# Spreading x over the partition quadrants with ScalarE and GpSimd copies in a dense 8192 x 8192 aggregation

### Which function is being tuned?

```python
# x: (8192, 64) f32, adj: (8192, 8192) f32, u: (8192, 64) f32
keep = (u >= 0.1).astype(x.dtype)
x_drop = x * keep / (1.0 - 0.1)
y = x + adj @ x_drop
m = mean(y, axis=-1); v = var(y, axis=-1)
out = (y - m) / sqrt(v + 1e-5)
```

### What does the change do?

The four selection matmuls of a step, the selection matrix and the four PSUM banks they wrote are gone. `x_rep` now holds, in each partition quadrant and for each shift 0 to 3, the quadrant of x that lies so many quadrants further on. GpSimd writes shift 0 (one copy of 128 partitions), ScalarE writes shifts 1, 2 and 3 (four, two and four copies of 32 or 64 partitions). PE picks its weights by shift. The order of ScalarE's and GpSimd's programs, and the waits in them, are changed to match.

```diff
@@ -80,7 +80,6 @@
         x_sb = sb("x_sb", [P, PIECES, PIECE])
         keep = sb("keep", [P, PIECES, PIECE], mybir.dt.float8e4)
         x_rep = sb("x_rep", [P, STEPS, Q, PIECE])
-        sel = sb("sel", [P, P])
         fold = sb("fold", [P, D])
         sums = u_in[:, 0:2, :].rearrange("p i f -> p (i f)")
         h = sb("h", [P, SPAN])
@@ -90,8 +89,7 @@
         neg_half = sb("neg_half", [P, TILES])
         rstd = sb("rstd", [P, TILES])
         acc = [psum(f"acc{i}", [P, 512]) for i in range(Q)]
-        spread = [psum(f"spread{i}", [P, 512]) for i in range(Q)]
-        agg = spread[0:2]
+        agg = [psum(f"agg{i}", [P, 512]) for i in range(HALVES)]
 
         adj_loaded = [sem(f"adj_loaded{i}") for i in range(RING)]
         columns_loaded = {(n, a, i): sem(f"columns_loaded{n}_{a}_{i}")
@@ -99,9 +97,9 @@
         last_loaded = [sem(f"last_loaded{i}") for i in range(len(LAST_PIECES))]
         x_loaded = [sem(f"x_loaded{i}") for i in range(PIECES)]
         x_kept = sem("x_kept")
-        spread_ready = sem("spread_ready")
         x_next_ready = [sem(f"x_next_ready{i}") for i in range(STEPS)]
-        x_rep_ready = [sem(f"x_rep_ready{i}") for i in range(STEPS)]
+        x_rep_by_act = [sem(f"x_rep_by_act{i}") for i in range(STEPS)]
+        x_rep_by_pool = [sem(f"x_rep_by_pool{i}") for i in range(STEPS)]
         turned = [sem(f"turned{q}") for q in range(Q)]
         quarter_used = sem("quarter_used")
         sums_copied = sem("sums_copied")
@@ -136,6 +134,19 @@
 
         def piece_cols(q, lo, hi):
             return slice((q % E * HB + lo) * B * E, (q % E * HB + hi) * B * E)
+
+        SHIFTS = {0: ((0, 0, P),), 2: ((0, 2 * B, 2 * B), (2 * B, 0, 2 * B)),
+                  1: tuple((r * B, (r + 1) % Q * B, B) for r in range(Q)),
+                  3: tuple((r * B, (r + 3) % Q * B, B) for r in range(Q))}
+
+        def spread_copies(s, shift):
+
+            for to, at, rows in SHIFTS[shift]:
+                yield x_rep[to:to + rows, s % STEPS, shift, :], x_next[at:at + rows, s % STEPS, :]
+
+        def used_before(s):
+
+            return (s // STEPS - 1) * Q + (s % STEPS + 1) * E
 
         def halves_h(b):
             return h[:, b * RH * D:(b + 1) * RH * D]
@@ -196,14 +207,14 @@
         def _(act):
             act.sem_inc(sums_copied, Q)
 
-            def copy_spread(s):
-
-                act.wait_ge(spread_ready, s + 1)
+            def spread(s):
+                act.wait_ge(x_next_ready[s % STEPS], s // STEPS + 1)
                 if s >= STEPS:
-                    act.wait_ge(quarter_used, (s // STEPS - 1) * Q + (s % STEPS + 1) * E)
-                for q in range(Q):
-                    last = nc.scalar.activation(x_rep[:, s % STEPS, q, :], spread[q][:, :], COPY)
-                last.then_inc(x_rep_ready[s % STEPS], 2)
+                    act.wait_ge(quarter_used, used_before(s))
+                for shift in (1, 2, 3):
+                    for to, at in spread_copies(s, shift):
+                        last = nc.scalar.activation(to, at, COPY)
+                last.then_inc(x_rep_by_act[s % STEPS], 1)
 
             def sums_of(q):
                 return sums[:, :].rearrange("f (n q r) -> f q n r", q=Q, r=B)[:, q]
@@ -215,14 +226,16 @@
                 for q in range(Q):
                     nc.scalar.activation(sums_of(q), acc[q][:, 0:COLS].rearrange("f (n r) -> f n r", r=B), COPY).then_inc(sums_copied, 1)
 
-            copy_spread(0)
+            spread(0)
+            spread(1)
             for g in range(G):
                 for c in range(C):
-                    for s in (1, 2):
-                        if g * C + c < LC or s == 1:
-                            copy_spread((g * C + c) * STEPS + s)
-                if g < G - 1:
-                    copy_sums(g)
+                    n = g * C + c
+                    if n < LC:
+                        spread((n + 1) * STEPS)
+                        if c == C - 1:
+                            copy_sums(g)
+                        spread((n + 1) * STEPS + 1)
             act.wait_ge(agg_ready, 2 * (G - 1))
             act.wait_ge(quarter_used, G * C * Q + len(LAST_PIECES) - Q)
             for q in range(2):
@@ -334,18 +347,12 @@
 
         @block.tensor
         def _(pe):
-            def spread_step(step):
-                for q in range(Q):
-                    part = slice(q * B, (q + 1) * B)
-                    last = nc.tensor.matmul(spread[q][:, :], sel[part, :], x_next[part, step, :], start=True, stop=True)
-                last.then_inc(spread_ready, 1)
-
             def product(step, block, e, r, moving, start, stop):
                 half = block % 2
                 part = slice(r * B, (r + 1) * B)
                 w, kq = divmod(block, Q)
                 col = (w * E + e) * D
-                return nc.tensor.matmul(acc[r][half * D:(half + 1) * D, 0:COLS], x_rep[part, step, kq, col:col + D],
+                return nc.tensor.matmul(acc[r][half * D:(half + 1) * D, 0:COLS], x_rep[part, step, (kq - r) % Q, col:col + D],
                                         moving[part], start=start, stop=stop)
 
             def products(q, blocks, start=False, stop=False):
@@ -372,15 +379,13 @@
                     last = nc.tensor.matmul(agg[b][:, k * D:(k + 1) * D], sums[:, n * P:(n + 1) * P], fold[:, :], start=True, stop=True)
                 last.then_inc(agg_ready, 1)
 
-            pe.wait_ge(const_ready, 2)
-            pe.wait_ge(x_next_ready[0], 2)
-            spread_step(0)
             with pe.Fori(0, LC) as n:
                 done = pe.snap((n + 1) * 2)
-                ahead = pe.snap((n + 2) * 2)
+                spreads = pe.snap(n + 1)
                 c = pe.snap(n % C)
                 pe.wait_ge(turned[0], done)
-                pe.wait_ge(x_rep_ready[0], done)
+                pe.wait_ge(x_rep_by_act[0], spreads)
+                pe.wait_ge(x_rep_by_pool[0], spreads)
                 with pe.If(c == 0):
 
                     pe.wait_ge(sums_copied, (n // C + 1) * Q)
@@ -388,22 +393,17 @@
                 with pe.Else():
                     products(0, range(2))
                 products(0, range(2, BLOCKS)).then_inc(quarter_used, 1)
-                pe.wait_ge(x_next_ready[1], done)
-
-                pe.wait_ge(h_ready, ((n + C - 1) // C + 1) * HALVES)
-                spread_step(1)
                 pe.wait_ge(turned[1], done)
                 products(1, range(BLOCKS)).then_inc(quarter_used, 1)
-                pe.wait_ge(x_next_ready[0], ahead)
-                pe.wait_ge(x_rep_ready[1], done)
-                spread_step(0)
+                pe.wait_ge(x_rep_by_act[1], spreads)
+                pe.wait_ge(x_rep_by_pool[1], spreads)
                 pe.wait_ge(turned[2], done)
                 products(2, range(BLOCKS)).then_inc(quarter_used, 1)
                 with pe.If(c == 0):
                     with pe.If(n > 0):
 
-                        pe.wait_ge(const_ready, 3)
-                        pe.wait_ge(x_rep_ready[0], ahead)
+                        pe.wait_ge(const_ready, 1)
+                        pe.wait_ge(h_ready, (n // C + 1) * HALVES)
                         fold_group(0)
                         fold_group(1)
                 pe.wait_ge(turned[3], done)
@@ -412,16 +412,17 @@
                     products(3, range(BLOCKS - 2, BLOCKS), stop=True).then_inc(quarter_used, 1)
                 with pe.Else():
                     products(3, range(BLOCKS - 2, BLOCKS)).then_inc(quarter_used, 1)
-            pe.wait_ge(x_rep_ready[0], CHUNKS * 2)
+            pe.wait_ge(x_rep_by_act[0], CHUNKS)
+            pe.wait_ge(x_rep_by_pool[0], CHUNKS)
             contract_last(0)
-            pe.wait_ge(x_next_ready[1], CHUNKS * 2)
-            spread_step(1)
             contract_last(1)
-            pe.wait_ge(x_rep_ready[1], CHUNKS * 2)
+            pe.wait_ge(x_rep_by_act[1], CHUNKS)
+            pe.wait_ge(x_rep_by_pool[1], CHUNKS)
             for j in range(2, len(LAST_PIECES)):
                 contract_last(j)
             pe.wait_ge(sums_copied, G * Q + 2)
             pe.wait_ge(sums_added, 2)
+            pe.wait_ge(h_ready, (G + 1) * HALVES)
             fold_group(0)
             fold_group(1)
 
@@ -431,9 +432,19 @@
 
                 pool.wait_ge(x_kept, min(s, PIECES - 1) + 1)
                 if s >= STEPS:
-                    pool.wait_ge(spread_ready, s - STEPS + 1)
+                    pool.wait_ge(x_rep_by_act[s % STEPS], s // STEPS)
+                    pool.wait_ge(x_rep_by_pool[s % STEPS], s // STEPS)
                 nc.gpsimd.tensor_tensor(x_next[:, s % STEPS, :], keep[:, s % PIECES, :], x_sb[:, s % PIECES, :],
-                                        ALU.mult).then_inc(x_next_ready[s % STEPS], 2)
+                                        ALU.mult).then_inc(x_next_ready[s % STEPS], 1)
+
+            def spread(s):
+                pool.wait_ge(x_next_ready[s % STEPS], s // STEPS + 1)
+                if s >= STEPS:
+                    pool.wait_ge(quarter_used, used_before(s))
```

(27 more changed lines are left out.)

### What did one profiled run look like?

The page is one execution under the profiler, slowest core; times in us unless marked ns, Lnnn a source line. Parts: engine busy times, 40 slices in busy tenths (PEclk is TensorE's granted clock), DMA queues, the critical chain, the costliest instruction groups (busy, mean ns, idle before and its releaser), DMA issues.

```text
span 689.2 us, 35796 instructions
## 1 busy us (share of the span) xinstructions
PE 575.7 (84%) x17024; PEld 420.2 (61%) x17024; DVE 592.9 (86%) x432; ACT 142.7 (21%) x287; POOL 119.1 (17%) x129
## 2 busy tenths in 40 slices
PE   1097699898989979898989989799778989889995
PEld 0055476576666756575656766577555757657775
DVE  0577789999889998979899998889988998899994
ACT  1021122311122221122222112322212122212220
POOL 4022111110311131011411004111311014101211
PEclk9999989999999989899989999999999999999998
DMA  8999999999999999999999999999999999999970
GB/s 324 401 407 376 395 417 410 421 419 407 423 422 422 422 422 419 417 412 416 386 423 422 417 425 421 424 420 421 418 421 422 423 421 422 421 402 410 396 278 17
DMA packets 44323, 274.95 MB, mean 399 GB/s; under 512 B 1616, under 2 KB 6224, under 8 KB 14608
## 3 DMA queue, kind: packets, MB, share of 16 engines
q1 hardware_dynamic: 42512, 269.62, 95.5%
q0 software_dynamic: 1520, 4.98, 1.9%
q10 hardware_dynamic: 272, 0.13, 0.1%
HBM read 272.63 MB, written 2.10 MB: 399 GB/s over the span
## 4 chain that ended last, share of the span: by engine, by line
DMA 41%; PE 33%; DVE 15%; issue 8%; POOL 1%; SPq 0%; POOLq 0%; DVEq 0%; ACT 0%
DMA adj_in<-adj 38%; PE acc L348 28%; DVE adj_t L252 14%; PE spread L340 4%; DMA x_sb<-x 4%; PE spread L372 2%; DVE stats L272 1%; POOL u_in L150 0%; POOL x_next L435 0%; DVE mean_var L277 0%; POOL x_sb L151 0%; DVEq L246 0%; POOLq L66 0%; POOL rstd L441 0%; SPq L151 0%
## 5 line engine op out<-in xcount | busy, mean ns | idle before, releaser
L252 DVE STREAM_TRANSPOSE adj_t<-adj_in 128x2048 f32<-128x2048 f32 x248 | 551.7, 2280 | 69.4 <-PE acc L348 37.8
L348 PE MATMUL acc<-adj_t,x_rep 32*64 32x256 f32 x16384 | 495.6, 392 | 99.6 <-DVE adj_t L252 91.3
L348 PEld LDWEIGHTS acc<-adj_t,x_rep 32*64 32x64 f32 x16384 | 385.1, 137 | 227.6 <-issue 149.9
L205 ACT ACTIVATE x_rep<-spread 128x512 f32<-128x512 f32 x256 | 132.2, 603 | 491.3 <-PE spread L340 491.3
L435 POOL TENSOR_TENSOR x_next<-keep,x_sb 128x512 f32<-128x512 fp8e4 x64 | 70.9, 1108 | 535.6 <-PE spread L340 502.3
L340 PE MATMUL spread<-x_next,sel 32*128 32x512 f32 x512 | 73.9, 647 | 6.4 <-POOL x_next L435 6.4
L340 PEld LDWEIGHTS spread<-x_next,sel 32*128 32x128 f32 x512 | 20.2, 184 | 30.6 <-issue 30.6
L441 POOL TENSOR_TENSOR rstd<-var_eps,neg_half 128x4 f32<-128x4 f32 x16 | 16.2, 1022 | 26.5 <-DVE var_eps L282 26.5
L261 DVE STREAM_TRANSPOSE adj_t<-adj_in 128x2048 f32<-128x2048 f32 (+1 forms) x10 | 17.7, 1845 | 0.0
L372 PEld LDWEIGHTS spread<-fold,u_in 128*128 128x128 f32 x128 | 14.9, 191 | 4.1 <-issue 2.7
L236 DVE TENSOR_SCALAR keep<-u_in 128x512 fp8e4<-128x512 f32 x8 | 3.2, 415 | 16.0 <-DMA x_sb<-x 16.0
(11 more groups left out here) (15 smaller groups left out, 9.4 us busy)
## 6 DMA issues: line engine op xcount, KB each, us to landing
adj_in<-adj SPq DMA_DIRECT2D x58, 4096.0 KB, 16.8
adj_in<-adj SPq DMA_DIRECT2D x8, 2048.0 KB, 15.3
adj_in<-adj SPq DMA_DIRECT2D x6, 1024.0 KB, 14.5
adj_in<-adj SPq DMA_DIRECT2D x4, 512.0 KB, 11.1
out<-h POOLq DMA_DIRECT2D x7, 256.0 KB, 7.2
u_in<-u POOLq DMA_DIRECT2D x6, 256.0 KB, 9.3
x_sb<-x POOLq DMA_DIRECT2D x6, 256.0 KB, 11.0
u_in<-u SPq DMA_DIRECT2D x2, 256.0 KB, 3.3
```

The costliest lines, as they stand in the source:

```text
L205: last = nc.scalar.activation(x_rep[:, s % STEPS, q, :], spread[q][:, :], COPY)
L252: nc.vector.transpose(dst[:, i], src).then_inc(turned[q], 1)
L348: return nc.tensor.matmul(acc[r][half * D:(half + 1) * D, 0:COLS], x_rep[part, step, kq, col:col + D], moving[part], start=start, stop=stop)
```

### How fast was the old version?

| | |
|---|---|
| median of 3 runs | 688.74 us (687.97 to 689.27) |
| profiled execution | 690.98 us, span 689.2 us, granted PE clock 0.956 |
| PE busy | 575.7 us (84%) |
| VectorE busy | 592.9 us (86%) |
| ScalarE busy | 142.7 us (21%) |
| GpSimd busy | 119.1 us (17%) |
| bytes moved | 274.95 MB, mean 399 GB/s |

### What was expected?

The prediction took the adjacency stream, about 420 GB/s without headroom, to set the pace. It summed 688.7 + 12 of empty queue - 3.5 of PE relief - 1.5 of dips = 695.7 us, range 687 to 704.

### What happened to the run time?

Change in run time: +1.4%.

The changed kernel takes 700.37 us (median, 698.55 to 702.50) against 689.0 us for the kernel before in the same comparison: ratio 1.0144, 95% interval 1.0113 to 1.0175, which is 9.9 us more at 689.0 us. (The two medians lie 11.4 us apart and the spans of the two profiled executions 8.5 us; where nothing else is said, differences go by the ratio.) The profiled execution took 699.46 us with a span of 697.7 us and a granted PE clock of 0.899.

A forecast was written before the change was run, and what follows sets the result against it.

The forecast's parts named there:

- PE's relief: In PE's unbroken final stretch: three or four removed 1.07 us spreads of selection matmuls give back about 3.5 us.
- the loads of pieces 4 and 5: At the start, GpSimd issues these u and x loads behind its second-step copy, some 16 us later than 42.73 us.
- its fourth transpose: VectorE stalls before this transpose, which leads to releasing a ring slot; adjacency data already asked for covers part of it.
- the second pair: One chunk later, the next loads wait likewise for PE's chunk to end at 77.9 us; VectorE resumed at 81.51 before.
- the first stall: VectorE waiting on the late first loads at the start leaves the adjacency queue empty for an estimated 5 us.
- 7 us for the second: VectorE's stall a chunk later leaves the adjacency queue empty for an estimated 7 us.
- dips in the rate: Slow slices of the adjacency stream, such as those at 386 and 405 GB/s, give back 1.5 us.
- ScalarE's ten copies a step: On ScalarE, ten copies instead of four at 603 ns, 6.0 us a step, fit beside about 7 us of PE work.
- GpSimd's copy: On GpSimd, one added copy a step, estimated at 1.1 us, not binding in the steady state.
- The rival on the other side: Late u and x pieces land quickly, the ring covers the stalls, only PE's relief stays: 684 us; chance of faster 0.17.

### Why was the prediction right, and which terms were mis-sized?

**The main cause.** The kernel got 9.9 us slower because the change put GpSimd's second-step copy, which waits for PE to finish a whole chunk, ahead of the loads of u and x in GpSimd's program. The copies themselves are not the cause. With the selection matmuls kept and only those loads held back in the same way, the kernel took 703.64 us, 13.7 us more than before. With the copies kept and the loads issued at once, it took 683.51 us, 7.0 us less than before. With the copies, the loads at once and dummy matmuls (nobody reads their result) that give PE its old load, it took 689.22 us, the time of the kernel before (ratio 0.9994): beside PE's relief, the copies and the issue of the loads earlier than before changed, taken together, nothing that shows.

**The order of the steps.** The prediction said that the loads of pieces 4 and 5 would move from 42.73 us to about 58 to 60 us, behind PE's work on the first chunk; they moved to 60.24 us. It said that VectorE would then stall before its fourth transpose, so that a ring slot is released late and the queue empties; VectorE idled 11.03 and 10.94 us, and the DMA share fell to 0.82 from 43 to 129 us. The direction and the chain held. For the second pair it took PE's end of the next chunk, 77.9 us, from the trace before, and did not shift it by the first stall: PE ended that chunk at 85 us, and the pair went out at 85.71.

**The size of the loss was too small.** The prediction gave 5 us of empty queue for the first stall and 7 us for the second, 12 in all. The core moved 331 instead of 401 GB/s from 43 to 129 us, 6.0 MB less, which is 14 us at 419 GB/s: about 7 us up to 86 us and about 8 behind it. So the first stall was the term set too low, at 5 us. With only the second pair of loads left as late as after the change, 4.4 MB were missing (350 GB/s), which is 10.5 us, and the kernel took 5.2 us more than before; its first pair still went out 3.6 us later than in the kernel before.

**What was given back.** The prediction took 3.5 us for PE's relief at the end and 1.5 us for dips in the rate, 5 in all. Measured: 14 us of queue lost, 9.9 us of time, so about 4.5 us given back. The two profiled executions, whose spans differ by 8.5 us, give about 6 us and show where it lies. Two-microsecond stretches of the end, before and then after (length, busy us of PE, PE loads, VectorE, ScalarE and GpSimd, granted PE clock, DMA share, GB/s):

```profile
665.00:667.00 2.00, 2.00 (x64) 1.11 (x47) 2.00 (x2) 0.00 (x0) 0.00 (x0) 1.00 1.10 344
667.00:669.00 2.00, 1.02 (x11) 0.20 (x6) 2.00 (x2) 1.50 (x4) 0.00 (x0) 1.00 0.27 89
```

```profile
679.00:681.00 2.00, 2.00 (x88) 2.00 (x76) 2.00 (x2) 0.00 (x0) 0.00 (x0) 1.00 0.84 274
681.00:683.00 2.00, 2.00 (x80) 1.49 (x72) 2.00 (x3) 0.00 (x0) 0.00 (x0) 1.00 0.13 38
```

By an estimate from these rows, the last load to the end of the span took about 21.8 us before and 17.0 us after, 4.8 us less where 3.5 were predicted. The dips gave about what was put on them: 418 and 419 GB/s from 129 to 645 us differ by 0.5 MB, 1.2 us, though the rates are rounded to 1 GB/s and the figure is as rough.

That the relief is PE's was tried: with loads at once and two dummy matmuls a step, together 1.13 us, back on PE, 683.51 became 689.22 us, the time of the kernel before. The table sets the time of each kernel against the queue time that it lost or won from 43 to 129 us (its rate against 401 GB/s, times 86 us, at 419 GB/s). The kernels with PE's load lightened come out 3 to 5 us under what the queue alone would give, those with PE's old load within about 1 us of it.

| kernel | GB/s | queue time, us | time by the ratio, us | difference, us |
|---|---|---|---|---|
| the change | 331 | +14.4 | +9.9 | -4.5 |
| copies, both pairs of loads earlier | 371 | +6.2 | +3.4 | -2.8 |
| copies, first pair earlier | 350 | +10.5 | +5.2 | -5.3 |
| copies, loads at once | 413 | -2.5 | -7.0 | -4.5 |
| selection matmuls, loads late | 329 | +14.8 | +13.7 | -1.1 |
| copies, both pairs earlier, dummy matmuls | 354 | +9.6 | +8.9 | -0.7 |
| copies, loads at once, dummy matmuls | 408 | -1.4 | -0.4 | +1.0 |

**Costs of the copies.** ScalarE's ten copies a step were costed at 603 ns each and took 628 ns, 6.4 us a step, which fitted in the time of two quarters of PE (3.7 us each). GpSimd's copy was put at 1.1 us and took 0.61 us. Neither bound the steady state. The Trainium skill, "Perfetto Trace Analysis", section "Optimizing Scalar/DVE Operations", gives ScalarE about 93 ns of access overhead per instruction on SBUF and 51 ns on PSUM; the copies from SBUF did take longer than those from PSUM, by 25 ns, though they also differ in shape (32 or 64 partitions against 128). The same section warns that GpSimd and VectorE share an SBUF read port, so that moving work from one of the two to the other may not help. Here GpSimd got 36 us more of work, not taken from VectorE, and VectorE's transposes took 2,280 ns before and 2,283 ns after, so this case shows no price of a shared port.

**The rival on the other side.** It said that the late pieces would land quickly on a draining queue, the ring would cover the stalls, and 684 us would remain. The first half is what happened to pieces 4 and 5: they landed 3.9 us after the last issue, against 13.3 us before (pieces 6 and 7: 9.2 against 11.9). The ring still did not cover the stalls. The kernel with the copies in which the loads were not late at all took 683.51 us.

### What carries over to other kernels?

An engine that computes and also issues loads runs in program order, so a copy with a long wait, placed ahead of an issue, delays every load behind it. When adding such a copy, ask what the engine still has to issue, and put the issue ahead of the wait. The stream here was saturated, and of some 14 us of empty queue time only about 1 us was won back in the middle; the work taken off PE paid mostly at the end, 4.8 us.

### What did the runs show of the hardware?

A small load landed sooner when the large stream beside it ran dry. The same 256 KB piece of x landed 13.3 us after its issue with the adjacency queue full (before; DMA share 0.97 from 43 to 64 us), and 3.9 us after it when that queue was running dry (after; share 0.68 from 64 to 86 us). Start of the issue and time to landing:

```profile
44.99 13.27 DMA x_sb<-x
```

```profile
62.51 3.94 DMA x_sb<-x
```

By the Trainium skill, "DMA: Bandwidth & Descriptors", section "Queues, rings and completion order", each DMA engine takes turns between the queue rows that have work, a packet at a time. The two landing times agree with sharing of that kind; no run here shows single turns.

A ScalarE copy between quadrants cost the same for 32 and for 64 partitions (628 and 629 ns for 512 columns), as the list of groups by form of the kernel after has it:

```profile
L216 ACT ACTIVATE x_rep<-x_next 32x512 f32<-32x512 f32 x512 | 321.5, 628 | 260.9 <-PE acc L355 251.4 <-POOL x_next L437 4.0
L216 ACT ACTIVATE x_rep<-x_next 64x512 f32<-64x512 f32 x128 | 80.5, 629 | 1.5
```

PE's mean granted clock was lower in the kernels in which PE had less to do: 0.956 before, 0.899 after, 0.91 in the fastest kernel, and 0.956 again in that kernel with the dummy matmuls. The mean matmul went from 392 ns before to 403 ns after; the kernel at 0.91 was the fastest of all, so the lower clock did not make it the slower one.
